# Routing chosen per batch, counts and one-hots in half precision, and token-shift mixing moved to ACT and DVE

**Trace summary.** How to read it: one execution, slowest core, us unless ns; L and a number is a source line. 1 busy time by engine, 2 the same in 40 slices (tenths; PEclk the granted TensorE clock), 3 DMA queues, 4 the chain that set the end, 5 groups by cost and what they waited for, 6 DMA issues and landing times.

```text
span 375.0 us, 4869 instructions
## 1 busy us (share of the span) xinstructions
PE 309.8 (83%) x1162; PEld 183.2 (49%) x1163; DVE 282.7 (75%) x534; ACT 146.8 (39%) x222; POOL 230.9 (62%) x240
## 2 busy tenths in 40 slices
PE   0798968569899999999699999699999999959400
PEld 0343423224456656565366565466566556648300
DVE  4928999998369699698389697399696971259993
ACT  2545552312552632724523624324526322208121
POOL 5404559855767777778467678276787753328364
PEclk9999999988999999999899999899999999969855
DMA  7999900251522224223124222123232469174333
GB/s 256 296 346 348 333 5 0 88 166 56 156 70 86 95 64 143 79 78 96 47 72 127 89 74 98 31 80 121 80 98 84 131 240 308 48 247 124 121 112 113
DMA packets 37895, 48.81 MB, mean 130 GB/s; under 512 B 3756, under 2 KB 33453, under 8 KB 37872
## 3 DMA queue, kind: packets, MB, share of 16 engines
q1 hardware_dynamic: 30864, 30.43, 25.5%
q0 software_dynamic: 7008, 18.10, 15.2%
HBM read 35.94 MB, written 13.63 MB: 132 GB/s over the span
## 4 chain that ended last, share of the span: by engine, by line
PE 50%; DVE 31%; issue 9%; another core or an unknown queue 2%; DMA 2%; ACT 1%; SPq 1%; POOL 0%; POOLq 0%; DVEq 0%; ACTq 0%
PE ps L610 42%; DVE wbig L1065 6%; DVE ohA L947 4%; PE ps L712 4%; PE ps L699 3%; DVE ohB L945 3%; DMA woT<-woT_in 2%; PE ps L619 1%; DVE arena L838 1%; DVE arena L972 1%; DVE wbig L1080 1%; SPq L261 1%; DVE wbig L1063 1%; DVE arena L1007 1%
## 5 line engine op out<-in xcount | busy, mean ns | idle before, releaser
L610 PE MATMUL ps<-wbig,arena 128*128 x576 | 205.9, 498 | 12.1 <-DVE arena L972 9.7
L610 PEld LDWEIGHTS ps<-wbig,arena 128*128 128x128 f32 x576 | 105.2, 194 | 75.7 <-issue 68.8
L424 POOL DMA_INDIRECT y_rows<-arena,s_idx x52 | 58.3, 1121 | 33.6 <-ACT arena L563 17.8
L558 ACT ACTIVATE arena<-ps 128x512 f32<-128x512 f32 x36 | 21.5, 597 | 84.6 <-PE ps L610 63.0
L972 DVE COPY arena<-ps 128x512 f32<-128x512 f32 x36 | 24.9, 690 | 35.0 <-PE ps L712 21.5
L977 DVE TENSOR_TENSOR arena<-arena,ps 128x512 f32<-128x512 f32 x36 | 24.5, 681 | 33.7 <-issue 21.7
L610 PE MATMUL ps<-arena 128*128 128x512 f32 x96 | 47.1, 638 | 1.0 <-DVE arena L838 1.0
L417 POOL DMA_INDIRECT arena<-xn_rows,g_idx x32 | 33.5, 1048 | 13.3 <-issue 9.6
L417 POOL DMA_INDIRECT xg<-xn_rows,g_idx x32 | 35.4, 1108 | 10.0 <-issue 9.1
L563 ACT COPY arena<-ps 128x512 f32<-128x512 f32 x36 | 21.1, 585 | 48.2 <-PE ps L610 39.0
L610 PEld LDWEIGHTS ps<-arena 128*128 128x128 f32 x96 | 18.6, 202 | 21.5 <-issue 19.4
(11 more groups left out here) (155 smaller groups left out, 430.0 us busy)
## 6 DMA issues: line engine op xcount, KB each, us to landing
wbig<-y_rows SPq DMA_DIRECT2D x3, 2048.0 KB, 9.0
wbig<-wg_in SPq DMA_DIRECT2D x2, 2048.0 KB, 13.3
wbig<-wu_in SPq DMA_DIRECT2D x2, 2048.0 KB, 18.9
rT<-x_in SPq DMA_DIRECT2D x4, 512.0 KB, 5.9
xn_rows<-rT SPq DMA_DIRECT2D x4, 512.0 KB, 4.1
kT<-x_in SPq DMA_DIRECT2D x8, 256.0 KB
wbig<-y_rows SPq DMA_DIRECT2D x8, 256.0 KB, 4.5
out<-wbig SPq DMA_DIRECT2D x8, 256.0 KB, 2.1
```

Of the source, the lines that this page charges most:

```text
L424: pool.indirect_dma_start(out=y_rows, in_=ysb[:, par, j, :], in_offset=None, out_offset=bass.IndirectOffsetOnAxis(ap=idx[:, n + j:n + j + ...
L558: nc.scalar.activation(sg[:, par], ps[:, B_G + 2 * par:B_G + 2 * par + 2, 0:D], ACT.Silu).then_inc(sg_ready, 1)
L610: ins = nc.tensor.matmul(dst, lhsT(c), rhs(c), start=(c == 0), stop=(c == C - 1))
```

**Timings so far.**

| | before |
|---|---|
| median of 3 runs | 379.39 us (378.05 to 383.15) |
| the profiled execution | 376.8 us, of which the span is 375.0 us |
| PE busy | 309.8 us (83%) |
| DVE busy | 282.7 us (75%) |
| POOL busy | 230.9 us (62%) |
| ACT busy | 146.8 us (39%) |
| PE busy from 28.60 to 52.00 us | 22.14 of 23.40 us |
| PE busy from 52.00 to 75.00 us | 13.97 of 23.00 us |
| DVE busy from 52.00 to 75.00 us | 22.83 of 23.00 us |
| PE busy from 100.00 to 338.00 us | 224.08 of 238.00 us |

**Computes.**

```python
xn = _layernorm(x, axis=-1)
shifted = jnp.pad(hidden, ((0, 0), (1, 0), (0, 0)))[:, :-1]
xk = hidden * time_mix_key + shifted * (1.0 - time_mix_key)      # xv, xr likewise
k = jnp.einsum('bsh,dh->bsd', xk, Wk)                            # v, r = sigmoid(...) likewise
rwkv = _wkv_scan(time_decay, time_first, k, v)
s = jnp.einsum('bsd,hd->bsh', r * rwkv, Wo)

logits = jnp.einsum('td,ed->te', xt, w_router)
probs = jax.nn.softmax(logits, axis=-1)
top_w, top_e = jax.lax.top_k(probs, TOP_K)
top_w = top_w / jnp.sum(jnp.abs(top_w), axis=-1, keepdims=True)
for e in range(N_EXPERTS):
    coeff = jnp.sum(jnp.where(top_e == e, top_w, 0.0), axis=-1)
    h = jax.nn.silu(xt @ w_gate[e]) * (xt @ w_up[e])
    out = out + coeff[:, None] * (h @ w_down[e])
x = x + s * silu(out)
```

**Modification.**

- The logits are evacuated by DVE and the experts chosen from them (not from the probabilities) for each batch on its own. The counts are made by matmuls of 0/1 matrices in half precision, a running prefix over the 16 tiles that also gives the totals; the positions of the four chosen experts are read off with MAX8. Softmax and the row weights are computed after the index table.
- `ohA` is built by one comparison for two tiles; the token's value is multiplied into `ohB`.
- The mixing is `(1 - m) * previous` on ACT, then `m * current + that` on DVE, for all twelve (batch, projection) pairs, in two sets of three buffers; POOL takes no part in it. DVE does eight of the twelve between the one-hots.
- Small loads go through ACT's queue and are waited for separately; the output weights are waited for only at the end. The first gathers read the index table itself.

```diff
@@ DVE, choice of experts
-            link(V.tensor_copy(totT, totals))
-            link(V.tensor_tensor_scan(flat(incl), flat(keep), flat(totT), 0.0, ALU.mult, ALU.add))
-            V.tensor_tensor(excl, incl, totT, ALU.subtract)
-            link(V.tensor_tensor(cmp, inner(incl[:, :, T - 1], T), jrow.unsqueeze(1).to_broadcast([P, E, T]), ALU.is_gt))
-            link(V.tensor_reduce(ntile, cmp, X, ALU.add))
+            link(V.tensor_scalar(ntilei, totals, float(P - 1), None, ALU.add))
+            link(V.tensor_scalar(ntr, ntilei, P - 1, None, ALU.bitwise_and))
+            link(V.tensor_tensor(ntile, ntilei, ntr, ALU.subtract))
             link(V.tensor_tensor_scan(tend, ones16, ntile, 0.0, ALU.mult, ALU.add))
...
+            link(V.tensor_tensor(pos, prefix[:, 0:T, :], base_row.unsqueeze(1).to_broadcast([P, T, E]), ALU.add))
+            link(V.tensor_tensor(pos, pos, sel, ALU.mult))
+            for t in range(T):
+                ins = V.max(k8[:, t, :], pos[:, t, :])
+            link(ins)
+            link(V.tensor_scalar(posi, k8[:, :, 0:TOPK], -1.0, None, ALU.add))
+            link(V.tensor_scalar(prowi, posi, P - 1, None, ALU.bitwise_and))
+            V.tensor_copy(prow, prowi)
+            V.tensor_tensor(ptile.rearrange("p (t s) -> p t s", t=T), posi, prowi, ALU.subtract).then_inc(digits_ready, 1)
...
-            link(V.tensor_tensor(eq4, by_slot(slot), srow.unsqueeze(1).unsqueeze(3).to_broadcast([P, T, TOPK, E]), ALU.is_equal))
-            link(V.tensor_tensor(pr4, eq4, by_slot(pos), ALU.mult))
-            link(V.tensor_reduce(pos4, pr4, X, ALU.add))
-            link(V.tensor_copy(posi, flat(pos4)))
@@ DVE, one-hots
+            MIX_AT = {0: (1, 0), 2: (1, 1), 4: (1, 2), 6: (2, 0), 8: (2, 1), 9: (2, 2), 11: (3, 0), 13: (3, 1)}
             for t in range(T):
...
+                if t in MIX_AT:
+                    mixed(*MIX_AT[t])
...
+                if t % 2 == 0:
+                    r = t % RING
+                    if t >= RING:
+                        dve.wait_ge(oh_used, t + 2 - RING)
+                    V.tensor_tensor(ohA[:, r:r + 2].rearrange("p r s n -> p (r s) n"),
+                                    iota_rows16.unsqueeze(1).to_broadcast([P, 2 * TOPK, NT]),
+                                    ptile[:, t * TOPK:(t + 2) * TOPK].unsqueeze(2).to_broadcast([P, 2 * TOPK, NT]),
+                                    ALU.is_equal)
                 for s in range(dve_slots(t)):
-                    V.tensor_scalar(ohB[:, t % RING, s], iota16, prow[:, t, s:s + 1], None, ALU.is_equal)
-                for s in range(TOPK):
-                    ins = V.tensor_scalar(ohA[:, t % RING, s], iota16[:, 0:NT], ptile[:, t, s:s + 1], val[:, s % 2, t:t + 1],
+                    ins = V.tensor_scalar(ohB[:, t % RING, s], iota16, prow[:, t, s:s + 1], val[:, 1 - s % 2, t:t + 1],
                                           ALU.is_equal, ALU.mult)
                 ins.then_inc(ohA_ready, 1)
@@ DVE and ACT, mixing
+            def mixed(b, w):
+                dve.wait_ge(shift_ready, b * 3 + w + 1)
+                for c in range(C):
+                    ins = V.scalar_tensor_tensor(out=mix[b % 2][w][:, c, :], in0=xnT[:, c, b, 1:SEQ + 1],
+                                                 scalar=vec[:, (2 + w) * C + c:(2 + w) * C + c + 1],
+                                                 in1=mix[b % 2][w][:, c, :], op0=ALU.mult, op1=ALU.add)
+                ins.then_inc(mix_ready, 1)
...
+                for c in range(C):
+                    ins = nc.scalar.activation(mix[b % 2][w][:, c, :], xnT[:, c, b, 0:SEQ], ACT.Copy,
+                                               scale=unmix[:, w * C + c:w * C + c + 1])
+                ins.then_inc(shift_ready, 1)
@@ PE
+            def count_rows(b):
+                pe.wait_ge(sel_ready, b + 1)
+                for t in range(b * TB, (b + 1) * TB):
+                    later = T - t
+                    nc.tensor.matmul(prefix[:, t + 1:, :], ones, sel[:, t, :].unsqueeze(1).to_broadcast([P, later, E]),
+                                     start=(t == 0), stop=False)
+                    ins = nc.tensor.matmul(prefix[:, t, :], before, sel[:, t, :], start=False, stop=(t == T - 1))
...
-            project(0, count_rows)
-            project(1)
+            project(0, between0)
+            project(1, lambda n: place_rows((0, 1, 1, 1, 1, 2)[n]))
             count_ended()
-            project(2, lambda n: place_rows((0, 2, 2, 2, 2, 2)[n]))
-            project(3, lambda n: place_rows((3, 3, 0, 0, 0, 0)[n]))
+            project(2, lambda n: place_rows((1, 1, 1, 2, 1, 1)[n]))
+            project(3, lambda n: place_rows((2, 1, 0, 0, 0, 0)[n]))
```

More of the change, by code:

```diff
@@ L88, in rwkv_times_moe @@
         xnT = carve(XNT).rearrange("p (c b s) -> p c b s", c=C, b=BATCH)
-        diff = [carve(MIXN).rearrange("p (c s) -> p c s", c=C) for _ in range(2)]
-        mix = [carve(MIXN).rearrange("p (c s) -> p c s", c=C) for _ in range(3)]
+        mix = [[carve(MIXN).rearrange("p (c s) -> p c s", c=C) for _ in range(3)] for _ in range(2)]
         wT = [carve(C * D).rearrange("p (c n) -> p c n", c=C) for _ in range(3)]
         at[0] = 0
+        xg_own = carve(2 * 2 * D).rearrange("p (b j n) -> p b j n", b=2, j=2)
         xTg = carve(2 * 2 * D).rearrange("p (b j c t) -> p b j c t", b=2, j=2, c=C)
@@ L106, in rwkv_times_moe @@
         wrou = sb("wrou", [P, C, E])
-        lgT = [kT[0:E, c, (BATCH - 1) * SEQ:] for c in range(2)]
         x_sb = rT[:, :, :].rearrange("p c (t n) -> p (c t) n", n=D)
-        EARLY, LATE = 18, 5
-        wdn_flat = wbig[:, 2 * C * E * D:]
-        scr_at, scr_end = [C * E * D - (EARLY + LATE) * D], [C * E * D - LATE * D]
+        SCR = 16
+        late = sb("late", [P, 7 * D])
+        lgT = vT[0:E, 1, :].rearrange("e (b s) -> e b s", b=BATCH)
+        scr_of, scr_at, scr_end = [wbig[:, 2 * C * E * D:]], [C * E * D - SCR * D], [C * E * D]
         def scratch(*shape):
@@ L131, in rwkv_times_moe @@
         mhalf = scratch(TB)
[L132 to L148, removed]
+        cgt = scratch(T)
+        gt, eq, pre, pos, lg = (scratch(T, E) for _ in range(5))
+        ntile, base_row, ones16 = (scratch(E) for _ in range(3))
+        ntilei = scratch(E).bitcast(i32)
+        m8, k8 = (scratch(T, 8) for _ in range(2))
+        ntr = scratch(E).bitcast(i32)
+        posi, prowi = (scratch(T, TOPK).bitcast(i32) for _ in range(2))
+        before, ones = (scratch(P // 2).bitcast(f16) for _ in range(2))
+        tdiag, tcol, ended = scratch(E)[0:E], scratch(1)[0:E], scratch(NT // 2).bitcast(f16)[0:E]
+        scr_of[0], scr_at[0], scr_end[0] = late, 0, 7 * D
+        prob, slot, keep, z = (scratch(T, E) for _ in range(4))
+        sel_flat = scratch(T * E // 2).bitcast(f16)
+        sel = sel_flat.rearrange("p (t e) -> p t e", t=T)
+        rsum, rinv, wsum, winv = (scratch(T) for _ in range(4))
+        ptile, prow = scratch(T * TOPK // 2).bitcast(f16), scratch(T, TOPK)
         val = scratch(2, T)
@@ L159, in rwkv_times_moe @@
         ohB = sb("ohB", [P, RING, TOPK, P], f16)
[L160 to L165, removed]
+        late_prod, eqs = (mix[0][w].rearrange("p c (u n) -> p (c u) n", n=TOPK * E) for w in range(2))
+        wsel, coef = (mix[0][2][:, 0, n * T * E:(n + 1) * T * E].rearrange("p (t n) -> p t n", t=T) for n in range(2))
+        flat_ohA = ohA[:, :, :, :].rearrange("p r s n -> p (r s n)").bitcast(f32)
+        signed, token, odd, high = (flat_ohA[:, n * NT:(n + 1) * NT] for n in range(4))
         y4 = wbig[:, 0:T * TOPK * D].rearrange("p (s t n) -> p t s n", t=T, s=TOPK)
@@ L255, in _ @@
                 sp.dma_start(x_sb[:, b * TB:(b + 1) * TB, :], x_v[:, b]).then_inc(x_in_s[b], 16)
[L256 to L261, removed]
+            sp.dma_start(woT[:, :, :], woT_in.rearrange("(c p) n -> p c n", p=P)).then_inc(wo_in, 16)
             for b in range(BATCH):
-                sp.wait_ge(xn_ready[b], 1)
+                sp.wait_ge(xn_ready[b], TB)
                 sp.dma_start(xn_v[:, b], x_sb[:, b * TB:(b + 1) * TB, :]).then_inc(xn_stored, 16)
@@ L438, in step @@
                         pool.wait_ge(proj_psum, BATCH * 3 * C)
-                    gather(i, u % XG, g_idx, 2 * u)
+                    gather(i, u % XG, tok_idx if isinstance(o, int) and o == 0 and u < XG else g_idx, 2 * u)
                     if u == 4:
@@ L486, in _ @@
         def _(act):
+            for dst, src in ((vec[:, :], vec_in), (wrou[:, :, :], wrouT_in.rearrange("(c p) n -> p c n", p=P))):
+                act.dma_start(dst, src).then_inc(route_in, 16)
+            for w, src in enumerate((wkT_in, wvT_in, wrT_in)):
+                act.dma_start(wT[w], src.rearrange("(c p) n -> p c n", p=P)).then_inc(proj_in, 16)
             def normalise(b):
@@ L546, in _ @@
                             nc.scalar.copy(dst, src).then_inc(proj_out, 1)
-                    if b + 1 < BATCH and w > 0:
-                        scale_diff(b + 1, w)
+                    if b == 0 and w == 0:
```

(112 more changed lines are left out.)

199 lines of the change are left out of this document (71 added, 128 removed).

**Effect.** New time over old: 0.974, so faster.

Ten runs of the changed kernel had a median of 364.74 us (359.09 to 368.32), ten of the kernel before 376.45 us (368.90 to 383.15). The ratio is 0.974, with a 95% interval of 0.9634 to 0.9845: it is faster, by 5.8 to 13.8 us; whether by more than 2% the interval leaves open. The ratio compares the fast runs of both kernels alone, the medians are of all ten, which is why the medians lie 11.7 us apart and the ratio gives 9.8 us. The profiled execution took 366.68 us and its span is 364.9 us, against 375.0 us.

A forecast was written before the change was run, and what follows sets the result against it. DVE's routing chain was taken to bound the stretch before the expert loop, TensorE after the change. A first transpose near 79 us, 14 us earlier, less 2 us for the row weights, gave 367 us, range 361 to 375 us.

The forecast's parts named there:

- a chain of 4.5 us for one of 12.1 us: DVE's operations from reading the counts to having the row digits: 12.1 us before, put at 4.5 us after.
- counts at about 36 us: Ahead of the row digits: choosing experts per batch lets the counts arrive at about 36 us, digits near 41.
- GpSimd's adds: Before the expert loop: stalls while GpSimd adds, such as 2.69 us for three comparisons, were to go; no total given.
- 9 us less DVE work: One-hots before the expert loop: one comparison for two tiles at 0.75 us, against 0.94 us a tile, saves 9 us.
- TensorE as the bound: One-hot stretch: DVE needs about 26 us, TensorE 31 us for 18 products and 4 us for placements, so TensorE bounds.
- the first transpose near 79 us: Start of the expert loop: first transpose of gathered rows near 79 us in place of 93.14 us, 14 us earlier.
- 41 plus 1.5 plus 35: Up to the first expert transpose: digits near 41 us, 1.5 us waiting for the first mixing, 35 us of TensorE work.
- the wait for the first mixing: Between the row digits and TensorE's products: a wait of 1.5 us.
- The prediction took 2 us off: Start of the expert loop: the row weights, now longer, run into DVE's first work there, costing 2 us.
- The strongest way to the other side: One-hot stretch: DVE and GpSimd disturb each other, TensorE waits at placements, weights delay the first pair; 380 us, no separate chance.
- Its loop of 35 us: In the 380 us case, the loop of one-hots and placements again takes 35 us or more.

**Why the prediction was right, and where it missed.**

**The outcome.** Forecast were 367 us, within 361 to 375 us, and a change of more than 2%. The median was 364.74 us, the ratio 0.974; the interval ends at 0.9845, so that more than 2% is likely but not settled.

**The main cause.** The kernel got faster because DVE has the row digits of the routing 11.65 us earlier, at 41.92 us in place of 53.57 us, and what follows moves with them, up to the 1.4 us lost on the way: the expert loop's first product on DVE comes 10.2 us earlier (89.49 in place of 99.71 us), and from there to the end both kernels take 275.3 to 275.4 us. With 7.9 us of idle work put back into DVE's chain ahead of the digits, that product came 7.6 us later and the kernel took 365.78 us against 359.40 us for the changed kernel on the same chip: two thirds of the whole gain there (9.5 us) gone by that alone.

**What made the digits early.** The prediction said: a chain of 4.5 us for one of 12.1 us, and counts at about 36 us because the experts are chosen batch by batch.

- The chain was right: 4.1 us. About 3.15 us of the 8.0 us saved are not fewer operations, though, but operations that GpSimd no longer holds up. In the kernel before, two operations of 16 elements took 1.71 and 1.80 us beside adds on GpSimd, now 0.19 and 0.17 us. With two such adds, on data that nobody reads, put back beside the chain, it took 7.35 us, the first product of the loop came 3.0 us later, and the kernel took 0.9832 of the kernel before in place of 0.9706. The prediction named GpSimd's adds without a size.
- The counts were read at 37.80 us, 3.64 us earlier (36 us was forecast), but the reason given was wrong. PE had them ready at 38.16 us in the kernel before already, and at 37.76 us now; DVE was busy until 41.44 us with the slot numbers (one operation of them at 2.25 us beside a GpSimd add from 37.70 to 39.70 us) and a mixing. Both stand later now, which gives 3.2 of the 3.64 us; this is read from the traces, no run moved them alone. The per-batch choice is not what does it: with one choice for all batches, as in the kernel before, and everything counted together, DVE read the counts at 35.14 us, and the kernel took 0.9655 of the kernel before against 0.9706, a difference within the noise. TensorE's clock stayed at 1.00 there, where it fell to 0.52 for 3 us in the changed kernel.

**The one-hot stretch.** The prediction expected 9 us less DVE work from the two-tile comparison, TensorE as the bound, and the first transpose near 79 us. Its own terms, 41 plus 1.5 plus 35, make 77.5 us; the 1.5 us up to 79 have no source. The transpose came at 82.19 us.

- The digits were 0.9 us later than forecast, and the wait for the first mixing was as forecast (1.5 us, to 43.43 us).
- From there to the last product's end it took 38.6 us and not 35. The step that failed is that GpSimd's one-hots were given no price: 24 of them took 31.4 us in place of 17.7, and TensorE waited 1.9 us for them and 1.3 us for DVE's, 3.2 us in all. A last 0.2 us went by between that end and the first transpose. So 0.9, 3.6 and 0.2 us, less the 1.5 us without a source, are the 3.2 us by which 79 us was missed. With a third one-hot a tile moved from GpSimd to DVE the waits shrank to 1.0 us and DVE's first product of the loop came 2.7 us earlier.
- DVE's saving was real and worth little, since TensorE was the bound as forecast: DVE stood idle for 4.5 us before the table. With the one-hots of before and all else as changed, digits to index table took 35.4 us in place of 34.5 us. So the new one-hots are worth about 1 us, while GpSimd's one-hots beside the old form took 19.3 us. The largest saving of DVE's own work was among the smallest in the time.
- The 1.85 us lost between digits and index table have a plain reason too. With the digits so much earlier, TensorE has 14 projection products left before the table where it had 8, about 1.8 us each; against that, its waits for one-hots fell from 9.4 to 3.2 us.

**The row weights.** The prediction took 2 us off because they now run into DVE's first work of the loop. They do, DVE has no idle time between them and that work, but the first transpose is 10.95 us earlier and the first product on DVE 10.22 us: 0.7 us was given back. On the way from the index table to that transpose 1.15 us had been won, mainly since the last four projection products took 7.11 us in place of 8.80 us: before, the waits for one-hots ended just ahead of them, and the clock was 0.61 from 84 to 87 us.

**The sum.** Forecast were 14 less 2, 12 us; the traces show 10.2 us, the medians 11.7 us and the ratio 9.8 us, with an interval of 5.8 to 13.8 us. That the total was so close is partly luck: 3.2 us too little waiting went one way, the 1.5 us without a source and 1.3 us too much for the weights the other. The strongest way to the other side, that DVE and GpSimd disturb each other in the one-hots and TensorE waits, was the right mechanism, but these waits came to 3.2 us, where a time of 380 us needed some 13 us more than the forecast. Its loop of 35 us came true (34.6 us from the digits to the index table); such a loop costs little when it starts 11.65 us earlier.

**What stays open.** Taking the mixing off GpSimd, the counts in half precision, the order of the small loads and the gathers that read the index table itself were not run alone. That leaves the share of each in the earlier digits and in the loop's start open, beyond what is said above.

**What to carry to other kernels.**

Look at what a busy engine has in front of a result that others have ready: 3.2 us came from DVE reading at once what had lain in PSUM, and that row is found by comparing when the producer ended with when the reader began. An operation of 16 elements that takes 1.8 us where its like takes 0.2 us may be one that is held up: look what GpSimd runs at that moment, here an add that ended with it, and try to move that, even to a busier engine. When work is shared between DVE and GpSimd, price GpSimd's share beside what DVE will then be doing, and give it the smaller part if a third engine waits for both.

**What the runs showed of the hardware that was not expected.**

- GpSimd's comparison of 128 elements took at least 0.60 us with one operation and 0.79 us with two in the traces before and after, but 1.3 us on average beside DVE's new one-hots and mixings, and one of them 4.7 us. With a third one of each tile's four on DVE it rose to 1.64 us each. From 70.6 to 73.5 us, with DVE idle, the last ones, four of them in whole or in part, fill 2.87 us.
- In the run of the changed kernel beside the others, TensorE's clock fell to 0.52 from 33 to 36 us after a wait of 1.60 us and a burst of small half-precision products; with the same wait in the kernel with the old one-hots, and with one of 1.34 us ahead of all the small products in the kernel with one choice, it stayed at 1.00. Whether it falls there differs between traces of nearly the same program: with the old one-hots the counts were read 2.85 us earlier (35.20 and 38.05 us), of which 1.2 us is the earlier first product (26.11 and 27.32 us) and the rest the slower clock.
- The clock also takes back what slack gives. With the digits 7.8 us later TensorE waited 2.1 us less for one-hots, and after standing idle for 8.32 us it needed 2.1 us more for its next two products, at a clock of 0.50.
